# Masking one attention unit in three on GpSimd instead of TensorE (layer 0 of a four-layer gated cross-attention model)

## Chip, cores and metric

One core of a Trainium2 chip runs the whole program. The metric is the device time of one execution in microseconds (us). The kernel before takes 2589.16 us, the median of three runs (2585.77 to 2591.81).

## What is computed

Four layers, each a gated cross-attention and a gated feed-forward block, on 8 batches of 100 tokens of width 128, with a context of 1444 rows for each batch. The change touches the attention of layer 0 alone:

```python
# layer 0: B = 8, 100 queries, 1444 keys, H = 16 heads of 8
qh, kh, vh = heads(q @ Wq.T + bq), heads(k @ Wk.T + bk), heads(v @ Wv.T + bv)
attn = einsum('bhqc,bhkc->bhqk', qh, kh) * SCALE
attn = where(mask == 0, -inf, attn)      # mask: 1 x 1 x 100 x 1444, the same for all batches and heads
attn = softmax(attn, axis=-1)
out = einsum('bhqk,bhkc->bhqc', attn, vh) @ Wo.T + bo
```

The other layers have their own attentions and feed-forward blocks, and the diff does not touch them.

## The kernel before, in words

The keys of a batch are cut into 12 chunks of 121 rows (the last has 113). A chunk and half of the heads make a **unit**: 24 units for a batch, 192 in layer 0, and a unit's tile is 121 keys x 8 heads x 100 queries, 800 columns of float32. For unit u of batch b:

- TensorE writes the scores into a slot of PSUM (`scores`, in `attention` of the TensorE program). In layer 0 two matmuls with an identity as weights first put the mask there (0, or -1e30 where the key is masked; 400 columns each), and then four matmuls of 200 columns (queries and keys split into bf16 parts) add the scores.
- ScalarE takes the exponential of the slot into `P3` in SBUF, one of three buffers (L1198). Each exponential counts up one semaphore, on which TensorE waits.
- TensorE multiplies by the values (`weigh`: eight float32 matmuls of 100 columns, which the trace shows as 16 records).

Between these lie the "max" groups of the next batch: two matmuls of 361 columns, which VectorE reduces to each head's largest score (L1627, with the mask added from `mask_rows` in SBUF). They make the shift that every exponential needs. All of these share a ring of three PSUM slots of two banks each.

`attention_order` writes the order out by hand, and every engine's program walks the same list. `weigh` of unit u stands behind the scores of unit u+2 (`LAG = 2`). The max groups are dealt out four to three units, so that two of them stand before a unit with u % 3 == 0 and one before the others. They run a little over four units ahead, and in the last batch there are none left.

The keys of batch b+2 are projected at units 6 and 7 of batch b. GpSimd then has the only work it had in layer 0's loop, `split_keys`: it waits for ScalarE's copies, subtracts the first bf16 part from the keys (L1409), waits until ScalarE has rounded the rest (`parts`, L1167, which stands in ScalarE's order behind the exponential of unit 10), and subtracts again (L1411). In GpSimd's walk through the list both subtractions stand at the entry `("keys", b+2, 1)`, behind unit 7. This happens for b = 0 to 5; the first two batches' keys are split before the units begin.

At the start VectorE builds `maskb` from the integer mask that a DMA put into `ctxk` (L1561 to L1563).

All matmuls are issued through one helper, so the profile gives them line L596.

Of the kernel before, what the change touches and what calls it, by code (L numbers as in the profile page):

```python
# [11 lines left out]
I32 = mybir.dt.int32  # L12
# [36 lines left out]
def flamingo(nc, A, out):  # L49
    ctx = ExitStack()  # L50
    with ctx:
# [55 lines left out]
        def carve(off, shape):  # L107
            n = 1
            for s in shape[1:]:
                n *= s  # L110
            v = arena[0:shape[0], off:off + n]
            if len(shape) == 3:
                v = v.rearrange("p (a b) -> p a b", a=shape[1])
            if len(shape) == 4:
                v = v.rearrange("p (a b c) -> p a b c", a=shape[1], b=shape[2])
            return v, off + n
# [25 lines left out]
        hl_w, o = carve(o, [32, 2 * T // 2])  # L142
        high_w, o = carve(o, [32, T // 2])
        maskw, o = carve(o, [128, NCH * T // 2])
        mask_rows_w, o = carve(o, [T, S2 // 2])
        masked_w, o = carve(o, [T, S2 // 2])
        assert o <= 13 * 1600, o
# [86 lines left out]
        def bc(v, shape, at):  # L234
            return v.unsqueeze(at).broadcast_to(shape)
# [111 lines left out]

        def attention_order(layer):  # L350
            order, unweighed = [], []

            def weigh():
                order.append(("own_" * unweighed[0][0].startswith("own") + "weigh",) + unweighed.pop(0)[1:] + (None,))

            def exp(kind, j, u):
                order.append((kind, j, u, "act"))
                unweighed.append((kind, j, u))
                if len(unweighed) > LAG:
                    weigh()  # L360

            def use(kind, j, u, who):
                order.append((kind, j, u, who))

            order += [("keys", 0, 0, "act"), ("keys", 0, 1, "act")]
            if layer == 0:
                order += [("queries", 0, 0, None)]
            order += [("parts", 0, 0, None), ("values", 0, 0, "act"), ("values", 0, 1, "act")]
            if layer == 0:
                order += [("mask", 0, 0, "act"), ("mask", 0, 1, "act")]  # L370
            for m in range(MAXES):
                use("max", 0, m, "dve")
                if m == 12:
                    order += [("keys", 1, 0, "act"), ("keys", 1, 1, "act"), ("parts", 1, 0, None)]
            use("row", 0, 0, "dve")
            placed, taken = 0, layer + 1
            for j in range(B):
                for u in range(2 * NCH):
                    ahead = -(-4 * (2 * NCH * j + u + LEAD) // 3)
                    while placed < min(ahead, MAXES * (B - 1)):  # L380
                        use("max", placed // MAXES + 1, placed % MAXES, "dve")
                        placed += 1
                    exp("exp", j, u)
                    if layer == 1 and u in (0, 1):
                        use("own_max", j, u, "dve")
                    if layer == 1 and u == 4:
                        use("own_row", j, 0, "dve")
                    if layer == 1 and u in (11, 12):
                        exp("own_exp", j, u - 11)
                    if layer == 1 and u == 16:  # L390
                        use("own_sums", j, 0, None)
                    if j + 1 < B and u in (1, 2):
                        use("values", j + 1, u - 1, "act")
                    if j + 2 < B and u in (6, 7):
                        use("keys", j + 2, u - 6, "act")
                    if j + 2 < B and u == 10:
                        use("parts", j + 2, 0, None)
                    if j + 1 < B and u == 20:
                        use("row", j + 1, 0, "dve")
                    if j > 0 and u == LAG:  # L400
                        use("sums", j - 1, 0, None)
                    if j > 0 and u > LAG:
                        k, late_one = divmod(u - LAG - 1, 2)
                        if k < taken + 2:
                            use("taken" if late_one else "turned", j - 1, k, None)
            while unweighed:
                weigh()
            use("sums", B - 1, 0, None)
            for k in range(taken + 2):
                use("turned", B - 1, k, None)  # L410
                use("taken", B - 1, k, None)
            return order
# [181 lines left out]
        def _(pe):  # L594
# [21 lines left out]
            def attention(layer):  # L616
# [5 lines left out]
                G = layer + 1  # L622
                nf = G + 2

                def scores(s, r, kst, key0, q, rows, c):
                    if layer == 0:
                        for i in range(2):
                            mm(bank(2 * s + i, r, GROUP), identb[0:r, 0:r], bc(maskb[0:r, c, :], [r, 4, T], 1), stop=False)
                    for t, pair in enumerate(range(q[1], q[1] + 4)):
                        m = mm(bank(2 * s + t // 2, r, GROUP)[:, (t % 2) * 2 * T:(t % 2 + 1) * 2 * T],  # L630
                               kst[0:rows, pair, key0:key0 + r], q[0][0:rows, pair, :], start=layer == 1)
                    m.then_inc(ring.full, 1)

                def weigh(exp, at, b, u, start, stop):

                    c, hh = u // 2, u % 2
                    r = ROWS[c] if exp == "exp" else T
                    d = ring.probs(exp, b, u)
                    pe.wait_ge(ring.emptied["act"], ring.emptied_count(exp, b, u))
                    for par in range(2):  # L640
                        for t in range(4):
                            h = 8 * hh + 2 * t + par
                            k = (2 * t + par) * T
                            col = (2 * hh + par) * T

                            m = mm(psum[32 * t:32 * t + 9, at, col:col + T],
                                   Vo[0:r, b % 2, c, h, :] if exp == "exp" else own_Vo[0:r, h, :],
                                   P3[0:r, d % PROBS, k:k + T], start=start and par == 0, stop=stop)
                    m.then_inc(sem(p + "probs_used"), 1)

                for kind, b, u, who in ORDER[layer]:
# [54 lines left out]
                    elif kind == "exp":  # L706
                        if u == 0:
                            if layer == 1 and b == 0:
                                pe.wait_ge(sem("a1_ones_set"), 1)
                            pe.wait_ge(sem(p + "shift_placed_0"), 32 * (b + 1))  # L710
                        scores(s, ROWS[u // 2], stacks[b % 2], u // 2 * CK, (queries[b % 3], 4 * (u % 2)), SHIFT + 4, u // 2)
                    elif kind == "own_exp":
                        if u == 0:
                            pe.wait_ge(sem(p + "shift_placed_1"), 32 * (b + 1))
                        scores(s, T, own_keys_st, 0, (queries[b % 3], 4 * u), SHIFT + 8, None)
                    elif kind == "weigh":
                        if u == 0:

# [685 lines left out]
        def _(pool):  # L1404
# [29 lines left out]
            for layer in (0, 1):  # L1434
                ring = rings[layer]
                if layer == 1:

                    invert_roots()
                    pool.wait_ge(sem("ffn0_out"), 1)
                    pool.memset(kst_w[SHIFT:SHIFT + 4, 0:4 * BT], PAIR_OF_ONES).then_inc(sem("a1_ones_set"), 1)  # L1440
                    pool.wait_ge(sem("a1_ones_set"), 1)
                    invert_roots()
                for kind, b, u, who in ORDER[layer]:
                    if kind == "keys" and u == 1:
                        split_keys(layer, (ring.emptied["act"], ring.emptied_count("keys", b, 1)), b + 1)
                    if kind == "own_row":
                        if b > 0:
                            pool.wait_ge(sem("a1_probs_used"), ring.probs("own_exp", b - 1, 1) + 1)
                        pool.tensor_copy(own_Vo[0:T, :, 0:8], vs[:, b, :].rearrange("p (h d) -> p h d", h=H)
                                         ).then_inc(sem("a1_own_values_placed"), 1)  # L1450
# [59 lines left out]
        def _(dve):  # L1510
            own = [0]

            def link(i):

                own[0] += 1
                i.then_inc(sem("dve_step"), 1)
                dve.wait_ge(sem("dve_step"), own[0])
# [41 lines left out]
            def place_mask():  # L1559
              dve.wait_ge(sem("first_loaded"), FIRST_LOADS)  # L1560
              link(dve.memset(maskb, 0.0))  # L1561
              link(dve.tensor_scalar(maskb[0:CK, 0:NCH - 1, :], mi[0:CK, 0:NCH - 1, :], 0, OFF, ALU.is_equal, ALU.mult))
              link(dve.tensor_scalar(maskb[0:LAST, NCH - 1, :], mi[0:LAST, NCH - 1, :], 0, OFF, ALU.is_equal, ALU.mult))  # L1563

            def split(parts, src, rest):

# [799 lines left out]
```

## Time and profile before

| | |
|---|---|
| median of three runs | 2589.16 us |
| the profiled execution | 2588.99 us, its span 2587.2 us |
| layer 0's units | from 96 us to about 480 us of the span |
| one batch of layer 0 | 50.8 us (from one key split of GpSimd to the next) |
| VectorE, ScalarE busy, whole span | 60%, 46% |

A row of the timeline gives start, duration, engine, line, operation, output and input by the program's names, count, and in brackets how long the engine had been idle before it and what ended that. PE is TensorE, PEld its weight loads, DVE VectorE, ACT ScalarE, POOL GpSimd. The ends of matmuls are modelled and overlap, so the distance between two starts tells more than a duration.

### The profile page before, as it was taken

How to read it: one execution, taken by the hardware profiler on the slowest of the kernel's cores; microseconds unless marked ns; L12 is line 12 of the kernel's file. 1: busy time of each engine (PE TensorE's matmuls, PEld its weight loads, DVE VectorE, ACT ScalarE, POOL GpSimd, SP SyncE). 2: the span in 40 equal slices, each digit the busy share in tenths (PEclk: the TensorE clock that was granted, in tenths of full speed). 3: DMA queues.
4: the chain of work that ended last, by engine and by line, in shares of the span. 5: the costliest groups of instructions: out<-in, count | busy, mean ns of one | idle time of the engine just before them, and what ended most of it. 6: DMA issues, size and time to landing. Idle time of an engine off the chain costs nothing.

```text
span 2587.2 us, 44536 instructions
## 1 busy us (share of the span) xinstructions
PE 2151.9 (83%) x18344; PEld 1348.5 (52%) x18344; DVE 1562.2 (60%) x2322; ACT 1192.6 (46%) x2283; POOL 568.4 (22%) x201
## 2 busy tenths in 40 slices
PE   4799999747888896459999999999999997555488
PEld 2467666524656564234555555555555544333366
DVE  5665666345666673667686868686868473543421
ACT  1345554312555454136575656575757561111132
POOL 1100110011100010144444444444444230000000
PEclk7799999866999998578999999999999988576689
DMA  5445442033445430200000000000000000023100
GB/s 84 72 73 90 55 64 34 1 52 50 60 65 70 66 41 9 77 1 0 13 1 13 1 13 1 13 1 13 1 1 1 13 1 12 5 103 83 46 1 7
DMA packets 100209, 84.33 MB, mean 33 GB/s; under 512 B 43233, under 2 KB 95331, under 8 KB 99627
## 3 DMA queue, kind: packets, MB, share of 16 engines
q1 hardware_dynamic: 99146, 81.39, 18.4%
q8 instruction: 142, 2.33, 0.4%
q10 hardware_dynamic: 864, 0.15, 0.1%
q14 instruction: 57, 0.46, 0.1%
HBM read 41.78 MB, written 0.41 MB: 16 GB/s over the span
## 4 chain that ended last, share of the span: by engine, by line
PE 54%; DVE 24%; ACT 6%; issue 6%; DMA 5%; POOL 2%; SPq 1%; DVEq 0%; ACTq 0%; POOLq 0%
PE psum L596 52%; DVE M L1949 6%; DMA ctxT<-in_ctxT 4%; DVE n L1879 4%; DVE arena L1632 3%; ACT arena L1314 2%; DVE arena L1934 2%; POOL rk L1471 1%; DMA M<-arena 1%; ACT arena L1198 1%; DVE stat L1960 1%; ACT arena L1163 1%; ACT arena L1167 1%; DVE n L1880 1%; DVE M L1968 1%
## 5 line engine op out<-in xcount | busy, mean ns | idle before, releaser
L1198 ACT ACTIVATE arena<-psum 121x800 f32<-121x800 f32 (+2 forms) x400 | 334.8, 839 | 328.2 <-PE psum L596 324.4
L1471 POOL TENSOR_TENSOR rk<-n,exponents 121x16 f32<-121x16 f32 (+1 forms) x112 | 348.4, 3111 | 498.3 <-DVEq L1881 498.1
L1314 ACT ACTIVATE arena<-psum,rk 121x100 f32<-121x100 f32 (+2 forms) x1248 | 310.2, 362 | 70.8 <-POOL rk L1471 51.5
L1627 DVE CUSTOM_DVE_ANT_0 arena<-psum,arena 100x722 bf16<-100x722 f32 x256 | 225.3, 907 | 143.1 <-PE psum L596 137.9
L1632 DVE TENSOR_REDUCE arena<-psum 100x1 f32<-100x722 f32 x256 | 222.5, 904 | 146.3 <-PE psum L596 145.9
L596 PE MATMUL psum<-qeff,xkT 128*121 128x400 f32 (+2 forms) x832 | 299.4, 503 | 5.7 <-DVEq L1939 5.4
L596 PE MATMUL psum<-arena 121*9 121x100 f32 (+3 forms) x6928 | 282.5, 256 | 7.5 <-ACT arena L1390 4.8
L596 PE MATMUL psum<-late,xkT 128*121 128x512 f32 (+2 forms) x448 | 227.8, 634 | 6.0 <-DVEq L1939 2.7
L596 PEld LDWEIGHTS psum<-qeff,xkT 128*121 128x121 f32 (+2 forms) x832 | 149.8, 183 | 157.8 <-issue 115.5
L596 PEld LDWEIGHTS psum<-arena 121*9 121x9 f32 (+3 forms) x6928 | 180.6, 97 | 65.6 <-ACT arena L1390 9.3
L1983 DVE TENSOR_TENSOR arena<-arena,mB 121x1600 f32<-121x1600 f32 (+1 forms) x96 | 201.2, 2136 | 5.5 <-DVE xn L1893 1.7
L1339 ACT ACTIVATE arena<-arena,kbias 121x1600 f32<-121x1600 f32 (+1 forms) x88 | 142.8, 1627 | 131.1 <-DVE arena L1983 129.5
L1949 DVE SCALAR_TENSOR_TENSOR M<-arena,kbias,M 121x800 f32<-121x800 f32 (+1 forms) x176 | 180.7, 1062 | 19.0 <-DVE arena L1934 15.9
L1409 POOL TENSOR_TENSOR qeff<-Psum,arena 128x1444 f32<-128x1444 f32 x16 | 46.9, 2928 | 604.7 <-ACT arena L1163 604.7
L1879 DVE TENSOR_REDUCE n<-Psum 121x16 f32<-121x1024 f32 (+2 forms) x104 | 126.9, 1220 | 42.1 <-ACT Psum L1293 39.6
L596 PE MATMUL psum<-arena,M 96*100 96x361 bf16 (+1 forms) x480 | 112.5, 350 | 37.9 <-DMA arena<-arena 18.4
L596 PE MATMUL psum<-arena,ctxk 121*128 121x400 f32 (+2 forms) x480 | 133.2, 428 | 2.8 <-ACT arena L1332 1.9
L596 PEld LDWEIGHTS psum<-late,xkT 128*121 128x121 f32 (+2 forms) x448 | 82.9, 191 | 100.4 <-issue 91.6
L1420 POOL TENSOR_TENSOR stat<-stat,exponents 100x8 f32<-100x8 f32 x10 | 16.4, 1639 | 536.9 <-DVEq L1524 536.9
L1293 ACT ACTIVATE Psum<-psum 121x1024 f32<-121x1024 f32 (+2 forms) x104 | 111.0, 1068 | 20.8 <-PE psum L596 20.3
L596 PE MATMUL psum<-arena,identb 121*121 121x400 bf16 (+1 forms) x384 | 101.0, 344 | 8.4 <-DMA M<-arena 4.9
L596 PE MATMUL psum<-arena,ctxT 121*128 121x400 f32 (+1 forms) x288 | 106.5, 513 | 1.1 <-ACT arena L1339 1.1
(433 smaller groups left out, 3167.9 us busy)
## 6 DMA issues: line engine op xcount, KB each, us to landing
ctxT<-in_ctxT SPq DMA_DIRECT2D x25, 722.0 KB, 4.9
arena<-arena SPq DMA_DIRECT2D x48, 181.5 KB, 5.8
late<-arena SPq DMA_DIRECT2D x48, 181.5 KB, 5.9
arena<-arena SPq DMA_DIRECT2D x48, 179.5 KB, 7.3
late<-arena SPq DMA_DIRECT2D x48, 179.5 KB, 7.4
ctxk<-in_ctx SPq DMA_DIRECT2D x11, 665.5 KB
arena<-in_e_W SPq DMA_DIRECT2D x2, 2048.0 KB, 10.2
M<-arena SPq DMA_DIRECT2D x132, 12.5 KB
```

Of the source, the lines that this page charges most:

```text
L596: return pe.matmul(o, l, r, start=start, stop=stop, skip_group_check=True, **k)
L1198: act.activation(P3[0:r, d % PROBS, :].rearrange("p (a k) -> p a k", a=2), slot(s, r, GROUP), ACT.Exp).then_inc(ring.emptied["act"], 1)
L1293: act.activation(sq[0:rows[c], :].rearrange(pair, a=2), slot(ring.slot_of("norm", b, c), rows[c], BANK), ACT.Square).then_inc(ring.emptied ...
L1314: i = act.activation(S_all[0:r, c, h * T:(h + 1) * T], bank(2 * s + k // 4, r, GROUP)[:, (k % 4) * T:(k % 4 + 1) * T], ACT.Copy, scale=rk[ ...
L1339: act.activation(S_all[0:rows[c], c, :], S_all[0:rows[c], c, :], ACT.Exp, bias=kbias[0:rows[c], b, c:c + 1] if c < NCH else no_bias[0:T, 0 ...
L1471: pool.tensor_tensor(rk[0:r, at, :], n2[0:r, at, :], exponents[0:r, 0, :], ALU.pow).then_inc(sem("a2_norms_inverted"), 1)
L1627: i = dve.tensor_tensor_reduce(masked[:, n % 2, :, :], slot(s, T, KQ), mask_rows[:, k0:k0 + 2 * KQ].rearrange("p (a k) -> p a k", a=2), 1. ...
L1632: i = dve.tensor_reduce(top, slot(s, T, KQ), AX.XY, ALU.max)
L1879: link(dve.tensor_reduce(n2[0:r, at, :], squares[0:r, :].rearrange("p (h d) -> p h d", h=H), AX.X, ALU.add))
L1934: link(dve.tensor_tensor(mine.rearrange("p (h q) -> p h q", q=T), bank(2 * ring.slot_of("score", b, 2 * c) + 1, r, GROUP) .rearrange("p (h ...
L1949: i = dve.scalar_tensor_tensor(out=M[0:r, cols], in0=S_all[0:r, c, cols], scalar=bias, in1=M[0:r, cols], op0=ALU.add, op1=ALU.max)
L1983: dve.tensor_tensor(S_all[0:r, c, :], S_all[0:r, c, :], mB[0:r, :], ALU.subtract).then_inc(sem("a2_scores_shifted"), 1)
```

## The change

The units with u % 3 == 1 (1, 4, 7, ..., 22: eight for each batch, 64 in layer 0) get no mask matmuls; the first score matmul starts the accumulation. After the exponential, GpSimd multiplies the tile's 32-bit patterns, taken as int32, by `keep`, which holds 1, or 0 where the key is masked, and `weigh` of such a unit waits for GpSimd instead of for ScalarE. `keep` lies where the integer mask lies, and VectorE makes it in place at the start with two more instructions.

```diff
+        keep = ctxk[...][:, 0:NCH * T].bitcast(I32).rearrange("p (c q) -> p c q", c=NCH)
...
+        def masked_late(u):
+            return u % 3 == 1
+        lates = [(b, u) for b in range(B) for u in range(2 * NCH) if masked_late(u)]
 def attention_order(layer):
             def exp(kind, j, u):
                 order.append((kind, j, u, "act"))
+                if layer == 0 and masked_late(u):
+                    order.append(("keep", j, u, None))
                 unweighed.append((kind, j, u))
 # TensorE
-                def scores(s, r, kst, key0, q, rows, c):
-                    if layer == 0:
+                def scores(s, r, kst, key0, q, rows, c, with_mask):
+                    if with_mask:
                         for i in range(2):
                             mm(bank(2 * s + i, r, GROUP), identb[0:r, 0:r], bc(maskb[0:r, c, :], [r, 4, T], 1), stop=False)
...
-                               kst[0:rows, pair, key0:key0 + r], q[0][0:rows, pair, :], start=layer == 1)
+                               kst[0:rows, pair, key0:key0 + r], q[0][0:rows, pair, :], start=not with_mask)
 # weigh
-                    pe.wait_ge(ring.emptied["act"], ring.emptied_count(exp, b, u))
+                    if layer == 0 and masked_late(u):
+                        pe.wait_ge(sem("a0_probs_kept"), lates.index((b, u)) + 1)
+                    else:
+                        pe.wait_ge(ring.emptied["act"], ring.emptied_count(exp, b, u))
 # GpSimd, in its walk through ORDER[layer], behind the entry of split_keys
+                    if kind == "keep":
+                        r, c = ROWS[u // 2], u // 2
+                        d = ring.probs("exp", b, u)
+                        pool.wait_ge(ring.emptied["act"], ring.emptied_count("exp", b, u))
+                        v = P3[0:r, d % PROBS, :].bitcast(I32).rearrange("p (h q) -> p h q", h=8)
+                        pool.tensor_tensor(v, v, bc(keep[0:r, c, :], [r, 8, T], 1), ALU.mult
+                                           ).then_inc(sem("a0_probs_kept"), 1)
 # VectorE, place_mask
+              link(dve.tensor_scalar(keep[0:CK, 0:NCH - 1, :], mi[0:CK, 0:NCH - 1, :], 0, None, ALU.not_equal))
+              link(dve.tensor_scalar(keep[0:LAST, NCH - 1, :], mi[0:LAST, NCH - 1, :], 0, None, ALU.not_equal))
```

## Rows read from the trace of the kernel before

**Rows 1.** The page, busy time of the engines and their shares of the span
```profile
PE 2151.9 (83%) x18344; PEld 1348.5 (52%) x18344; DVE 1562.2 (60%) x2322; ACT 1192.6 (46%) x2283; POOL 568.4 (22%) x201
```

**Rows 2.** Busy time by stretch: length, PE, PEld, DVE, ACT, POOL, granted clock
```profile
100.00:440.00 340.00, 329.55 (x4278) 234.76 (x4276) 209.49 (x499) 173.71 (x216) 35.22 (x12) 1.00 0.42 65
```

**Rows 3.** Groups by shape, 75 to 480 us: the mask matmuls of 121 rows
```profile
L596 PE MATMUL psum<-arena,identb 121*121 121x400 bf16 x352 | 92.5, 344 | 6.9 <-DMA M<-arena 4.9
```

**Rows 4.** Timeline of batch 2, units 10 to 15, with the key split
```profile
222.35 0.84 ACT L1198 ACTIVATE arena<-psum 121x800 f32<-121x800 f32 x1 [0.90 <-PE psum L596]
223.09 1.39 ACT L1167 CAST arena<-qeff 128x1444 bf16<-128x1444 f32 x1
224.55 2.93 POOL L1411 TENSOR_TENSOR arena<-qeff,arena 128x1444 bf16<-128x1444 f32 x1 [2.95 <-ACT arena L1167]
226.09 0.54 PE L596 MATMUL psum<-arena 121*9 121x100 f32 x16
226.56 0.51 PE L596 MATMUL psum<-late,M 96*100 96x361 bf16 x2
226.91 0.50 PE L596 MATMUL psum<-arena,identb 121*121 121x400 bf16 x2
227.25 0.51 PE L596 MATMUL psum<-mB,arena 100*121 100x200 bf16 x4
...
227.80 0.84 ACT L1198 ACTIVATE arena<-psum 121x800 f32<-121x800 f32 x1 [0.76 <-PE psum L596]
...
231.19 0.54 PE L596 MATMUL psum<-arena 121*9 121x100 f32 x16
```

**Rows 5.** Timeline of GpSimd: second subtraction, first and last of six in the units
```profile
122.99 2.94 POOL L1411 TENSOR_TENSOR arena<-qeff,arena 128x1444 bf16<-128x1444 f32 x1 [2.53 <-ACT arena L1167]
...
376.88 2.94 POOL L1411 TENSOR_TENSOR arena<-qeff,arena 128x1444 bf16<-128x1444 f32 x1 [2.96 <-ACT arena L1167]
```

**Rows 6.** One line's instructions: ns shortest/median/longest, first and last start
```profile
L1409 POOL TENSOR_TENSOR qeff<-Psum,arena x16: 2914/2930/2938, 15.7 to 907.9; 128x1444 f32<-128x1444 f32 x16
L1456 POOL TENSOR_TENSOR ctxT<-ctxT,w_lnxg x3: 3418/4141/4148, 1075.2 to 1760.1; 128x1536 f32<-128x1536 f32 x3
L1627 DVE CUSTOM_DVE_ANT_0 arena<-psum,arena x233: 900/909/911, 74.7 to 439.4; 100x722 bf16<-100x722 f32 x117
```

**Rows 7.** Timeline of batch 7, where no max groups are left
```profile
445.00 0.84 ACT L1198 ACTIVATE arena<-psum 113x800 f32<-113x800 f32 x1 [0.46 <-PE psum L596]
...
447.50 0.54 PE L596 MATMUL psum<-arena 113*9 113x100 f32 x16
```

**Rows 8.** Timeline of TensorE in layer 1: long gaps, and work after one
```profile
637.84 2.74 PE L596 MATMUL psum<-ctxT,w_ka 128*128 128x361 f32 x4 [3.44 <-DMA ctxT<-in_ctxT]
...
746.02 0.86 PE L596 MATMUL psum<-arena 121*9 121x100 f32 x16
746.81 2.18 PE L596 MATMUL psum<-ctxT,w_ka 128*128 128x361 f32 x4
...
848.61 1.45 PE L596 MATMUL psum<-ctxT,w_ka 128*128 128x361 f32 x4 [2.75 <-DMA ctxT<-in_ctxT]
...
900.61 1.52 PE L596 MATMUL psum<-ctxT,w_ka 128*128 128x361 f32 x4 [3.34 <-DMA ctxT<-in_ctxT]
```

**Rows 9.** Busy time in 8 us behind such gaps; the granted clock stands third last
```profile
637.00:645.00 8.00, 7.16 (x52) 4.50 (x52) 1.53 (x2) 3.28 (x5) 0.00 (x0) 0.66 0.10 19
...
743.00:751.00 8.00, 7.07 (x55) 4.59 (x56) 2.05 (x3) 4.31 (x6) 0.28 (x1) 0.79 0.08 16
...
848.00:856.00 8.00, 6.33 (x61) 4.18 (x61) 2.55 (x4) 4.68 (x6) 1.02 (x1) 1.00 0.09 16
900.00:908.00 8.00, 6.91 (x54) 4.51 (x55) 2.05 (x3) 4.15 (x6) 0.11 (x1) 0.79 0.09 16
```

**Rows 10.** Timeline of the start, where VectorE builds the mask
```profile
31.49 0.59 PE L596 MATMUL psum<-identb,arena 121*100 121x121 bf16 x8
...
35.24 0.91 DVE L1597 MEMSET psum<- 128x1024 f32 x1 [7.24 <-ACT gates L1172]
```

More of the change, by code:

```diff
@@ L144, in flamingo @@
         maskw, o = carve(o, [128, NCH * T // 2])
+        keep = ctxk[:, :, :].rearrange("p c d -> p (c d)")[:, 0:NCH * T].bitcast(I32).rearrange("p (c q) -> p c q", c=NCH)
         mask_rows_w, o = carve(o, [T, S2 // 2])
@@ L710, in attention @@
                             pe.wait_ge(sem(p + "shift_placed_0"), 32 * (b + 1))
-                        scores(s, ROWS[u // 2], stacks[b % 2], u // 2 * CK, (queries[b % 3], 4 * (u % 2)), SHIFT + 4, u // 2)
+                        scores(s, ROWS[u // 2], stacks[b % 2], u // 2 * CK, (queries[b % 3], 4 * (u % 2)), SHIFT + 4, u // 2,
+                               layer == 0 and not masked_late(u))
                     elif kind == "own_exp":
@@ L714, in attention @@
                             pe.wait_ge(sem(p + "shift_placed_1"), 32 * (b + 1))
-                        scores(s, T, own_keys_st, 0, (queries[b % 3], 4 * u), SHIFT + 8, None)
+                        scores(s, T, own_keys_st, 0, (queries[b % 3], 4 * u), SHIFT + 8, None, False)
                     elif kind == "weigh":
```

## The prediction, made before the kernel was run

> **What bounds the kernel now.** First the page: TensorE is busy for 83% of the span, GpSimd for 22% [rows 1]. A share over the whole span says little here, so next come the stretches of layer 0. In its units TensorE is busy for 329.55 of 340 us at the full clock (1.00, 2.4 GHz), VectorE for 209.49, ScalarE for 173.71 and GpSimd for 35.22 [rows 2]. Layer 0 is bound by TensorE, so a matmul taken out there is time gained, unless what takes its place makes TensorE wait. GpSimd looks free, but what matters is when it is busy: all of its 12 instructions there are key splits, the second of each pair six times from 122.99 to 376.88 us [rows 5]. The timeline around one of them is what the sum hangs on [rows 4].
>
> **What is removed.** Two mask matmuls in each of 64 units, 128 of the 384 (352 of them with 121 rows [rows 3]). The 344 ns in that row are the latency of one; what a pair costs TensorE is the distance of starts. In unit 13 the mask starts at 226.91 and the scores at 227.25 [rows 4]: 0.34 us. No other wait should eat this: the ring's slots are wanted 0.34 us sooner, but in three units VectorE has only four reductions of 0.91 us [rows 6], 3.6 us, and three units take 5.10 us from the weighing of unit 10 to that of unit 13 [rows 4], 4.76 after the change. So 64 x 0.34 = **21.8 us removed**.
>
> **What GpSimd's multiply costs.** The form (int32, 121 x 800, in place, second operand broadcast) is not in the trace. Nearest are two float32 forms: the plain subtraction of 1444 columns, 2.93 us, and the in-place multiply by a broadcast row of 1536 columns, 3.418 us at its shortest and 4.141 us in the middle [rows 6]. By column these are 2.03, 2.23 and 2.70 ns, and for 800 columns 1.62, 1.78 and 2.16 us. The middle one has the form of the new instruction, so I take **1.8 us**. The long ones belong to layer 2. In layer 0 the subtraction lasts 2.914 to 2.938 us whether VectorE works or not, and VectorE's reductions 900 to 911 ns [rows 6], so I see no contention there. A float32 row need not hold for int32. I bound the cost by 0.9 us (half the value taken) and 2.93 us (the whole subtraction row).
>
> The Trainium skill has a rule that could speak against 1.8 us: "SBUF — State Buffer", section "Who interferes with whom", says that a VectorE instruction with two SBUF inputs keeps a GpSimd instruction that reads SBUF waiting, and that one with at most one SBUF input does not. Layer 0's reduction reads PSUM and one SBUF operand. By the rule it stays out of the way, and the trace agrees with its 2.914 to 2.938 us [rows 6]; were it otherwise, the 2.16 us above would hold.
>
> **Where the multiply is hidden.** `weigh` of the late unit stands two units behind it. In the ordinary case (unit 13) ScalarE starts at 227.80 and the weighing at 231.19 [rows 4]: 3.39 us. Needed are 0.84 (exponential) + 0.07 (ScalarE to GpSimd: the cast ends at 224.48, L1411 starts at 224.55 [rows 4]) + 1.8 + 0.15 (to TensorE, with its weight load; my estimate from that same 0.07 on both steps) = 2.86 us. It fits, with 0.53 us to spare. Queued behind the waiting `weigh` is all of TensorE's program, and behind that VectorE and ScalarE; behind GpSimd's multiply stands nothing but the next one, except at the split.
>
> **Where it is not hidden: unit 10.** GpSimd walks the list in order, so the multiply of unit 10 stands behind both subtractions of the key split, and the second of them waits for ScalarE's cast, which runs only after the exponential of unit 10 itself. From rows 4, counted from the start of that exponential (222.35): cast from 0.74 to 2.13, second subtraction from 2.20 to 5.13, multiply from about 5.18 to 6.98, weighing at 7.1. Before, it started at 226.09, which is 3.74. TensorE stands still for 7.1 - 3.74 = 3.4 us, in each of the six batches that split keys [rows 5]: 6 x 3.4 = **20.4 us added**. It does not win this back, since TensorE is what bounds the units after it too.
>
> **The last batch.** Without max groups a unit is short: from the exponential at 445.00 to its weighing at 447.50 there are 2.50 us [rows 7], against the 2.86 needed. That is 0.36 us of wait. There are nine late units in this stretch (22 of batch 6, and the eight of batch 7); two of them, 4 and 7, have by the order a transposition or the projection of the heads in between, which covers it. 7 x 0.36 = **2.5 us added**.
>
> **The clock.** A gap of 3.4 us in TensorE's work can cost more than itself. Layer 1 has six gaps of 2.75 to 3.44 us in front of a key projection (first, fifth and sixth in [rows 8]). In the 8 us behind them the granted clock is 0.66 once, 0.79 four times and 1.00 once (first, third, fifth and sixth of them in [rows 9]); 0.79 over 8 us is 3.4 us at half clock (1.2 GHz) and the rest at the full one. At half clock a `weigh` takes 0.79 us (746.02 to 746.81 [rows 8]) and at full 0.47 (226.09 to 226.56 [rows 4]), so 3.4 us give 2.0 us of work: about 1.4 to 1.5 us lost. Layer 0's gaps are as long, and the work around them is denser. I take five falls of six, 5 x 1.45 = **7.2 us added**; bounds are none and six with one twice as long (10 us).
>
> **The start.** Two more VectorE instructions in `place_mask`, of some 1.2 and 0.2 us. They stand ahead of the mask transpositions, which TensorE begins at 31.49. VectorE was done with the mask at 28.0 (35.24 less the 7.24 us that it then idled for the gates), so there are 3.5 us to spare for TensorE and 7.24 for VectorE [rows 10]. Hidden: 0. The 0.34 us by which unit 22 comes nearer to the next batch's shift DMA I also cost at nothing, since no wait for that DMA shows in layer 0 but in the first batch [rows 3].
>
> **The sum.** -21.8 + 20.4 + 2.5 + 7.2 = +8.3 us. On the profiled execution's 2588.99 us (which stands 0.2 us under the median) that gives **2597 us**.
>
> **The rivals.**
>
> *The clock holds.* TensorE is busy 97% in layer 0, more than around layer 1's gaps, and one of those six gaps had no fall either. Then -21.8 + 20.4 + 2.5 = +1.1: **2590 us**, not slower by what can be measured. It decides at whether fewer than two or three of the gaps bring a fall. Against it: five of six did.
>
> *The multiply is cheap.* At 0.9 us the weighing of unit 10 comes 2.5 us late instead of 3.4 (15 us), the last batch waits for nothing, and gaps this short bring perhaps one fall (1.5 us): -21.8 + 15 + 1.5 = -5.3: **2583.7 us**. For it: only that no row shows the integer form. Against it: every two-operand row of GpSimd costs 2.0 ns a column or more [rows 6].
>
> *The integer multiply is dear.* At 2.93 us the need is 3.99 us, above the 3.39 of an ordinary unit: 0.6 us in some 35 of the ordinary late units (21 us), 1.5 us in 7 of the last (10 us), 4.5 us at each of six unit 10s (27 us), and six falls (9 us): -21.8 + 67 = +45: **2634 us**. It decides from about 2.3 us on. In the Trainium skill "GPSIMD Engine Reference", section "When to use GPSIMD", says that the ordinary elementwise path computes in float32 and names the integer add as the exception; by that the float32 rows would hold for this multiply. No row here shows it.
>
> **Chances.** The sum as it stands 0.48, the clock holds 0.27, cheap 0.12, dear 0.13. The likeliest case by itself spans 2592 to 2603 (three to six falls, the multiply from 1.65 to 2.0 us, of which each 0.1 us is worth 0.6 us at unit 10 and 0.7 in the last batch). The range, with the clock rival below and a part of the dear one above, is 2585 to 2616; it leaves out the cheap case's lower half and most of the dear one. What a measurement of this kernel can tell from no change is about 0.2%, 5.2 us. Slower by more: 0.85 of the first case, a tenth of the second and all of the last, 0.57. Within: 0.31. Faster: 0.12, the cheap case with a little of the second.
>
> **What the new profile would show.** L596 matmuls with `identb` of 121 and 113 rows in layer 0: 256 instead of 384. A new GpSimd group of 64 with a mean near 1.8 us. In six batches, one idle of TensorE of about 3.3 us that ends with this group, some 4.7 us after ScalarE's cast began; every other wait for it under 0.5 us and only in the last batch. The clock of 100 to 440 us at 0.96 to 0.98 instead of 1.00. The time from one key split to the next: 50.8 us (253.89 for five [rows 5]) becomes about 52.7. I am wrong if the six idles are absent or much shorter, if ordinary units wait too, or if the clock stays at 1.00 in that stretch.

## The result

The changed kernel takes 2610.78 us (median of four runs, 2609.49 to 2612.81) against 2588.79 us (four runs) before: a ratio of 1.0086, with an interval of 1.0068 to 1.0103. It is 22 us slower. The forecast was 8 us slower, 2597 us. So the direction held and the size did not. The term that was furthest off is that of the clock.

The page of the changed kernel, busy time of the engines (answers [rows 1]):

```profile
PE 2149.5 (82%) x18216; PEld 1340.0 (51%) x18216; DVE 1566.1 (60%) x2324; ACT 1193.3 (46%) x2283; POOL 671.0 (26%) x265
```

TensorE has 128 matmuls fewer and GpSimd 64 instructions more, as the diff says. The busy time of the stretch of [rows 2], with its columns:

```profile
100.00:440.00 340.00, 308.19 (x3894) 215.47 (x3894) 196.88 (x469) 164.25 (x204) 115.15 (x63) 0.94 0.44 65
```

Groups by shape, 75 to 500 us, of the masks (answers [rows 3]) and of the multiply:

```profile
L604 PE MATMUL psum<-arena,identb 121*121 121x400 bf16 x240 | 64.9, 353 | 6.9 <-DMA M<-arena 4.9
...
L1463 POOL TENSOR_TENSOR arena<-arena,ctxk 121x800 int32<-121x800 int32 x56 | 89.8, 1604 | 226.4 <-ACT arena L1210 226.4
```

TensorE is busy for 308 us of 340 instead of 330, although it has less to do, and the granted clock fell from 1.00 to 0.94. The int32 multiply takes 1.604 us.

The key split of batch 2 in the timeline (answers [rows 4]; L1210 is the exponential, L1179 the cast, L1423 the second subtraction, L1463 the multiply):

```profile
228.33 0.84 ACT L1210 ACTIVATE arena<-psum 121x800 f32<-121x800 f32 x1 [0.56 <-PE psum L604]
...
229.06 1.39 ACT L1179 CAST arena<-qeff 128x1444 bf16<-128x1444 f32 x1
...
230.53 2.92 POOL L1423 TENSOR_TENSOR arena<-qeff,arena 128x1444 bf16<-128x1444 f32 x1 [2.61 <-ACT arena L1179]
...
231.63 0.51 PE L604 MATMUL psum<-mB,arena 100*121 100x200 bf16 x4
...
233.41 1.60 POOL L1463 TENSOR_TENSOR arena<-arena,ctxk 121x800 int32<-121x800 int32 x1
235.07 0.54 PE L604 MATMUL psum<-arena 121*9 121x100 f32 x16 [2.93 <-POOL arena L1463]
...
237.45 0.87 PE L604 MATMUL psum<-arena,identb 121*121 121x400 bf16 x2
238.12 0.87 PE L604 MATMUL psum<-mB,arena 100*121 100x200 bf16 x4
238.92 0.86 PE L604 MATMUL psum<-arena 121*9 121x100 f32 x16
```

This is the gap as it was worked out: the exponential of unit 10, then the cast, then the subtraction, then the multiply behind it, and TensorE idle for 2.93 us. What follows is the second half of the story. From 237.45 on the same matmuls that start 0.34 and 0.44 us apart at the full clock (226.91, 227.25, 227.69 in the timeline of before) start 0.67 and 0.80 us apart: the clock is at 1.2 GHz. In the other batches the fall can have set in earlier. Behind four of the six gaps the first weighing already takes 0.79 us to the next start (179.23 to 180.02 in batch 1), where behind this one it takes 0.47 (235.07 to 235.54).

The list of waits, 100 to 440 us, of TensorE and of its weight loads (who waited for whom, us in total, times, longest):

```profile
PEld psum L604 <- POOL arena L1463: 18.7, 6, 3.1
PE psum L604 <- POOL arena L1463: 17.6, 6, 2.9
```

Both rows are the same six gaps. Outside them no unit of that stretch waits for GpSimd.

From one key split to the next (columns as in [rows 2]; the five stretches of before last 50.35 to 50.78 us at a clock of 1.00):

```profile
116.39:169.15 52.76, 47.51 (x606) 33.18 (x610) 30.97 (x73) 25.92 (x32) 18.66 (x11) 0.97 0.50 82
169.15:224.98 55.83, 50.59 (x622) 35.23 (x626) 31.44 (x76) 26.11 (x32) 18.65 (x10) 0.91 0.44 65
224.98:278.15 53.17, 47.93 (x623) 33.58 (x626) 31.43 (x76) 26.11 (x32) 18.65 (x10) 0.97 0.49 74
278.15:332.67 54.52, 49.28 (x623) 34.37 (x626) 31.44 (x76) 26.09 (x32) 18.64 (x10) 0.94 0.47 59
332.67:387.25 54.58, 49.34 (x623) 34.40 (x626) 31.45 (x76) 26.31 (x34) 18.65 (x10) 0.94 0.44 59
```

Every stretch holds one gap of the same length. The last four also hold the same work (the first is 0.43 us shorter in the kernel before). These four differ by up to 2.7 us, and the longer ones are those with the lower clock.

### The profile page after: what moved, and what is told of

Same layout as the page of the kernel before. It is cut to its first block, busy times and chain, and to the rows that moved or that the text cites. A ratio compares the mean times of both kernels' runs of the same rounds, so it can differ in the third digit from the quotient of the medians.

```text
span 2607.7 us, 44346 instructions
## 1 busy us (share of the span) xinstructions
PE 2149.5 (82%) x18216; PEld 1340.0 (51%) x18216; DVE 1566.1 (60%) x2324; ACT 1193.3 (46%) x2283; POOL 671.0 (26%) x265
## 4 chain that ended last, share of the span: by engine, by line
PE 54%; DVE 24%; ACT 6%; issue 6%; DMA 5%; POOL 4%; SPq 1%; DVEq 0%; ACTq 0%; POOLq 0%
PE psum L604 51%; DVE M L1970 6%; DMA ctxT<-in_ctxT 4%; DVE n L1900 4%; DVE arena L1653 3%; ACT arena L1326 2%; DVE arena L1955 2%; POOL rk L1490 1%; DMA M<-arena 1%; POOL arena L1423 1%; DVE stat L1981 1%; ACT arena L1210 1%; ACT arena L1175 1%; ACT arena L1179 1%; DVE n L1901 1%
## 5 line engine op out<-in xcount | busy, mean ns | idle before, releaser
L1210 ACT ACTIVATE arena<-psum 121x800 f32<-121x800 f32 (+2 forms) x400 | 335.2, 840 | 344.0 <-PE psum L604 339.8
L1463 POOL TENSOR_TENSOR arena<-arena,ctxk 121x800 int32<-121x800 int32 x64 | 102.7, 1604 | 263.3 <-ACT arena L1210 263.3
```

Of the source, the lines that this page charges most:

```text
L1210: act.activation(P3[0:r, d % PROBS, :].rearrange("p (a k) -> p a k", a=2), slot(s, r, GROUP), ACT.Exp).then_inc(ring.emptied["act"], 1)
L1463: pool.tensor_tensor(v, v, bc(keep[0:r, c, :], [r, 8, T], 1), ALU.mult).then_inc(sem("a0_probs_kept"), 1)
```

## The experiments

All times are medians, and the kernel before is near 2588.5 us throughout. Ratios are to that kernel. The names at the head of each are those that the expectations use.

### e3_only_ten: only unit 10 of batches 0 to 5 is late

```diff
-        def masked_late(u):
-            return u % 3 == 1
+        def masked_late(b, u):
+            return u == 10 and b + 2 < B
```

> Only unit 10 of batches 0 to 5 is masked on GpSimd, six units in all. Theory (queue and clock): nearly nothing is saved (2 us) and the whole price is paid, 17.6 us of gaps and about 16 us of clock: 2620 us (2612 to 2625), clock of 100 to 440 us at 0.94 to 0.96. Rival (the clock costs next to nothing, the rest of the loss comes from the other 58 multiplies): 2604 us.

Measured: 2618.83 us, ratio 1.0118 (1.0101 to 1.0135). Six multiplies, out of 64, cost 30 us; the waits for them are 17.6 us in six, as in the changed kernel, and the clock of 100 to 440 us is 0.96. So the whole loss comes from unit 10, and the other 58 late units are a gain.

### e4_busy_gap: the gap filled with matmuls that nobody reads

```diff
                     if layer == 0 and masked_late(u):
+                        if u == 10 and b + 2 < B:
+                            for _ in range(48):
+                                mm(bank(6 + b % 2, CK, BANK)[:, GROUP:GROUP + T], identb[0:CK, 0:CK], maskb[0:CK, 0, :])
                         pe.wait_ge(sem("a0_probs_kept"), lates.index((b, u)) + 1)
```

> The changed kernel, but ahead of its wait at unit 10 of batches 0 to 5 TensorE issues 48 matmuls of 100 columns whose results are never read (into columns of a bank that nothing uses then). They fill the gap without shortening it. Theory (about half of the loss is the clock): the gaps stay lost, but the clock of 100 to 440 us goes back to 1.00 and the kernel takes 2595 us (2591 to 2600), 16 us less than the changed one. Rival (the gap alone costs, and the clock has no part): 2611 us as the changed one, or more if the 48 matmuls outlast the gap.

Measured: 2593.70 us (ten runs), ratio 1.0017 (1.0005 to 1.0029), 17 us less than the changed kernel with 288 matmuls more. The timeline of batch 2 of this kernel:

```profile
227.82 2.54 PE L604 MATMUL psum<-arena,identb 121*121 121x100 bf16 x42
...
230.59 0.55 PE L604 MATMUL psum<-arena 121*9 121x100 f32 x16 [0.23 <-POOL arena L1466]
```

Three of its stretches between key splits (columns as above):

```profile
168.81:220.50 51.69, 49.15 (x671) 35.45 (x674) 31.46 (x76) 26.11 (x32) 18.66 (x11) 1.00 0.48 71
220.50:272.16 51.66, 49.12 (x671) 35.44 (x674) 31.46 (x76) 26.10 (x32) 18.66 (x11) 1.00 0.50 77
...
323.85:375.55 51.70, 49.15 (x671) 35.45 (x674) 31.46 (x76) 26.31 (x34) 18.67 (x11) 1.00 0.47 63
```

The useful work waits just as long, but TensorE is not idle. All five stretches have the full clock; the first takes 51.26 us and the others 51.66 to 51.70. Against the changed kernel the stretches are 1.5, 2.8 and 4.1 us shorter where that one had a clock of 0.97, 0.94 and 0.91. This is the clock's price by itself. (This view begins at 228.0 us and so counts the last 42 of the 48 matmuls; the first of them starts at 227.49.)

### e1_not_ten and e2_split_behind: the gap taken away in two ways

The first leaves the mask of unit 10 with TensorE where keys are split:

```diff
+        def masked_late(b, u):
+            return u % 3 == 1 and not (u == 10 and b + 2 < B)
```

> Unit 10 of batches 0 to 5 keeps its mask matmuls; the other 58 late units stay with GpSimd. Theory (GpSimd's queue and the clock): the changed kernel loses 17.6 us in six gaps of 2.93 us and some 16 us to the clock that falls behind them, and both come from unit 10 alone; then no gap over 1 us is left behind a multiply, the clock of 100 to 440 us is 1.00, and 58 masks of 0.25 to 0.34 us less, with some 5 us of it lost to waits that come nearer, give 2573 us (2570 to 2578). Rival (the multiply itself is what costs, by its hand-overs or by slowing the other engines, in every late unit): the kernel stays near the changed one, above 2600 us. Rival (the removed masks bring next to nothing, as other waits take their place): 2587 to 2590 us.

The second keeps all 64 late units and moves GpSimd's second subtraction behind the multiply of unit 10:

```diff
             def split_keys(layer, copied, count):
                 ...
                 pool.tensor_tensor(kr, kf, kparts[:, 0, :], ALU.subtract).then_inc(sem(p + "keys_rest"), 1)
+            def split_rest(layer, count):
+                p = f"a{layer}_"
                 pool.wait_ge(sem(p + "key_parts_2"), count)
                 pool.tensor_tensor(kparts[:, 2, :], kr, kparts[:, 1, :], ALU.subtract
                                    ).then_inc(sem(p + "keys_split"), 1)
...
                 for kind, b, u, who in ORDER[layer]:
                     if kind == "keys" and u == 1:
                         split_keys(layer, (ring.emptied["act"], ring.emptied_count("keys", b, 1)), b + 1)
+                    if kind == "parts":
+                        split_rest(layer, b + 1)
```

> All 64 late units stay, but GpSimd's second subtraction of the key split moves behind the multiply of unit 10 in its program (to the entry of the list at which ScalarE rounds the keys). Theory (queue order): as the kernel without unit 10, with six masks more taken out: 2571 us (2568 to 2577), clock 1.00, no gap at unit 10; the subtraction starts some 0.4 us later than before and nobody waits for it. Rival (the multiply itself costs): above 2600 us. Rival (the later split delays the keys of batch b+2): waits of TensorE for the stacked keys, 2 to 5 us in each batch, 2585 us or more.

Measured: 2577.72 us, ratio 0.9951 (0.9934 to 0.9967), and 2576.30 us, ratio 0.9956 (0.9935 to 0.9977). Both beat the kernel before, so the idea of the change is sound, and what loses is the place of unit 10's multiply in GpSimd's queue. The timeline of e2_split_behind at unit 10 of batch 2:

```profile
218.24 1.60 POOL L1468 TENSOR_TENSOR arena<-arena,ctxk 121x800 int32<-121x800 int32 x1 [1.33 <-ACT arena L1210]
...
219.79 2.94 POOL L1426 TENSOR_TENSOR arena<-qeff,arena 128x1444 bf16<-128x1444 f32 x1
...
221.06 0.54 PE L604 MATMUL psum<-arena 121*9 121x100 f32 x16
```

The multiply is done 1.2 us before its weighing. But the gain is 12 us and not 21.8. From the first exponential to the last, layer 0's units take 363.8 us instead of 379.8: 16.0 us for 64 masks, 0.25 us each. Some 4 us more are lost behind layer 0, where nothing was changed; that difference stays open, as said below. Its waits, 100 to 440 us, show two places where TensorE's new time goes; before they were 1.7 us for ScalarE's key copy (7 times, longest 0.2) and 5.2 us for VectorE at the row (6 times, longest 0.9):

```profile
PE psum L716 <- DVEq L1637: 8.2, 7, 1.2
PE psum L604 <- ACT arena L1175: 3.7, 7, 0.6
```

### e7_six_of_eight: units 7 and 19 keep their masks

```diff
+        def masked_late(b, u):
+            return u % 3 == 1 and u not in (7, 19)
```

> As e2_split_behind, but units 7 and 19 keep their mask matmuls. In its trace TensorE waits longer than before at two places of each batch, by 0.34 us for ScalarE at the key projection behind unit 7 and by 0.30 us for VectorE's last maximum behind unit 19. Theory (those two masks were hidden already): the time stays, 2576 us (2573 to 2580). Rival (each removed mask is worth the same, and only less than 0.34 us): a quarter of the gain is lost, 2580 us or more.

Measured: 2575.40 us, ratio 0.9940 (0.9918 to 0.9961), no more than with all eight. The medians could hide a microsecond or two, but the traces agree: from the second key split on, one batch takes 48.7 us in both. So the masks of units 7 and 19 were worth nothing. Unit 7's stands in front of the key projection, where TensorE waits for ScalarE anyway, 0.2 us before and 0.6 after. Unit 19's is not hidden in that way, as the expectation has it. Its scores stand ahead of the last max group (247.15 and 248.11 in the changed kernel), so VectorE's work behind that group comes sooner too, and what was won is lost there. The groups by shape, 96 to 480 us, of VectorE's copy behind a batch's last maximum, first of the kernel before:

```profile
L1606 DVE COPY arena<-arena 100x16 f32<-100x16 f32 x7 | 1.2, 175 | 0.2
```

then of the changed kernel:

```profile
L1627 DVE COPY arena<-arena 100x16 f32<-100x16 f32 x7 | 3.3, 465 | 0.2
```

The 16-column copy takes 0.29 us longer, and it starts while GpSimd multiplies unit 19 (248.66 to 250.26 in the changed kernel, the copy at 249.84). TensorE waits behind it for the row: 1.2 us instead of 0.9. With unit 19's mask back on TensorE the copy takes 176 ns again in this kernel, and 175 in e9 below.

### e5_short_gap and e8_half_ten: how long a gap the clock bears

The first is the kernel before with a wait in the same place and no multiply; the second halves the multiply of e3_only_ten.

```diff
+                    if layer == 0 and u == 10 and b + 2 < B:
+                        pe.wait_ge(sem("a0_keys_split"), b + 3)
```

> The kernel before, with all its mask matmuls and no multiply; only the weighing of unit 10 in batches 0 to 5 also waits for the second subtraction of the key split. By the rows of before that comes 1.5 us after the weighing was due: a gap of about half the length. If the clock falls behind every gap: 9 us of gaps and some 15 us of clock, 2612 us. If it falls only behind long ones: 2597 us (2595 to 2600), clock of 100 to 440 us at 1.00.

```diff
 # e8_half_ten, on top of e3_only_ten; TensorE masks the second bank
-                        v = P3[0:r, d % PROBS, :].bitcast(I32).rearrange("p (h q) -> p h q", h=8)
+                        v = P3[0:r, d % PROBS, 0:GROUP].bitcast(I32).rearrange("p (h q) -> p h q", h=4)
```

> As e3_only_ten, but GpSimd multiplies only the first 400 of unit 10's 800 columns, and TensorE masks the other bank. The multiply takes 0.8 us less, so the gap should be 2.1 us instead of 2.93. If the clock falls behind every such gap: 12.7 us of gaps and some 12 us of clock, 2612 us. If 2.1 us is too short for it: 2600 us, clock at 1.00.

Measured: 2604.90 us, ratio 1.0063 (1.0042 to 1.0085), with gaps of 1.46 us; and 2610.20 us, ratio 1.0077 (1.0048 to 1.0105), with gaps of 2.22 us. Between key splits of e5_short_gap:

```profile
169.84:222.16 52.32, 49.17 (x639) 34.94 (x642) 31.26 (x76) 26.11 (x32) 5.86 (x2) 1.00 0.45 70
222.16:276.01 53.85, 50.70 (x639) 35.80 (x642) 31.25 (x76) 26.10 (x32) 5.87 (x2) 0.97 0.46 73
```

and of e8_half_ten:

```profile
225.11:279.56 54.45, 50.55 (x638) 35.71 (x641) 31.27 (x76) 26.10 (x32) 6.72 (x4) 0.97 0.46 71
```

With 1.46 us three of six gaps brought a fall and three did not. Two of the falls lie between splits (0.97 each, 1.5 us longer than the neighbours without one), the third behind the last split (0.97 from 382.15 to 435). With 2.22 us each of the five stretches between splits shows 0.97. So for e8 the reading "behind every such gap" holds (2612 us expected). For e5 neither reading does, 2612 or 2597 us: the short gap costs clock half the time.

### e6_two_in_three, e9_no_19_20 and e10_no_20: more masks, and the place where GpSimd and VectorE meet

```diff
 # all three with the split of e2_split_behind
+        def masked_late(b, u):                # e6
+            return u % 3 == 1 or (u % 3 == 2 and not (u in (8, 11) and b + 2 < B))
 # e9: the same, and u not in (7, 19, 20);   e10: the same, and u != 20
```

> The split order of e2_split_behind, and the units with u % 3 == 2 late as well (but 8 and 11 in the batches that split keys): 52 more masks go. Theory (TensorE's time is what counts, as long as GpSimd keeps up: 14 to 16 multiplies of 1.6 us and 5.9 us of splits in some 46 us): with a fifth to a quarter of the masks falling on waits, 13 us less than e2_split_behind, 2563 us (2559 to 2568). Rival (GpSimd falls behind, since two multiplies and their hand-overs in three units leave 1 us): gaps behind the multiply around the split, 2575 us or more.

Measured: 2590.09 us, ratio 1.0010 (0.9999 to 1.0022). The gain of e2_split_behind is gone. That is neither the theory nor the rival as written, since TensorE waits for no multiply around the split. VectorE's timeline of batch 2 at the end of its maxima:

```profile
233.83 0.19 DVE L1631 TENSOR_REDUCE arena<-arena 100x16 f32<-100x32 f32 x1
234.05 0.46 DVE L1632 COPY arena<-arena 100x16 f32<-100x16 f32 x1
234.54 1.53 DVE L1635 TENSOR_SCALAR arena<-arena 100x32 f32<-100x32 f32 x1
236.11 0.19 DVE L1636 TENSOR_TENSOR arena<-arena 100x32 f32<-100x32 f32 x1
...
236.87 0.25 DVE L1672 CAST arena<-psum 32x100 bf16<-32x100 f32 x1 [0.57 <-PE psum L716]
```

and GpSimd's and TensorE's in the same place:

```profile
232.88 3.16 POOL L1468 TENSOR_TENSOR arena<-arena,ctxk 121x800 int32<-121x800 int32 x2 [1.41 <-ACT arena L1210]
...
236.50 0.33 PE L716 MATMUL psum<-ident,arena 100*32 100x100 f32 x1 [2.85 <-DVEq L1637]
```

GpSimd's two multiplies run from 232.88 to 236.04. The copy ends where the first is over, the scaling of 32 columns (0.18 us elsewhere) where the second is, and the reduction ahead of them, which also falls into the first multiply, is not delayed. TensorE waits 2.85 us for the row, and the clock of 100 to 440 us is 0.94 again.

> As e6_two_in_three, but units 7, 19 and 20 keep their mask matmuls. In e6's trace VectorE's copy and scaling of 16 and 32 columns behind the last maximum of a batch take 0.46 and 1.53 us instead of 0.18 and 0.18, while GpSimd multiplies units 19 and 20; TensorE then waits 2.9 us for the row, and the clock falls behind it. Theory (that contention and its clock falls are all that was wrong with two in three): the two take 0.18 us again, TensorE's wait for the row is 0.9 us, the clock of 100 to 440 us 1.00, and five more masks a batch at 0.34 us give 13 us less than e2_split_behind: 2563 us (2560 to 2567). Rival (GpSimd's load of 13 multiplies a batch loses it elsewhere, or VectorE becomes the bound): 2572 us or more.

> As e6_two_in_three, but unit 20 alone keeps its mask matmuls; 7 and 19 stay late. If the long scaling of e6 came from the multiply of unit 20 alone: copy 0.46, scaling 0.18 us, the wait for the row 1.2 us, and within 3 us of e9_no_19_20. If unit 19's multiply is enough for it, the scaling stays above 1 us and the time near 2590 us.

Measured: e9_no_19_20 2561.58 us, ratio 0.9893 (0.9871 to 0.9915); e10_no_20 2569.06 us, ratio 0.9931 (0.9911 to 0.9950). The groups of the two small instructions, 96 to 470 us, in e9_no_19_20:

```profile
L1635 DVE TENSOR_SCALAR arena<-arena 100x32 f32<-100x32 f32 x7 | 1.3, 182 | 0.2
L1632 DVE COPY arena<-arena 100x16 f32<-100x16 f32 x7 | 1.2, 175 | 0.2
```

and in e10_no_20:

```profile
L1632 DVE COPY arena<-arena 100x16 f32<-100x16 f32 x7 | 3.2, 462 | 0.2
L1635 DVE TENSOR_SCALAR arena<-arena 100x32 f32<-100x32 f32 x7 | 1.3, 182 | 0.2
```

As expected, unit 20's multiply holds the scaling and unit 19's the copy, each by itself. In both kernels the clock of 100 to 440 us is 1.00. By its median e9_no_19_20 beats the kernel before by 27 us and the changed one by 49. The 7.5 us between the two medians, where 3 at most were expected, are more than their traces show: from the second key split on both take 47.0 to 47.1 us a batch, and their runs overlap (2555.54 to 2571.90 and 2566.96 to 2572.55). Which of the two is the faster is not shown.

## Why the prediction was right and where it was wrong

By its own steps:

- **GpSimd's multiply**, 1.8 us from the broadcast row [rows 6]: 1.604 us, just under the plain subtraction's 1.62. The broadcast row was the wrong neighbour, the bounds held, and int32 cost nothing extra, so the "dear" rival fell.
- **The gap at unit 10**, 3.4 us in six batches: 2.93 us in six batches, 17.6 us for 20.4. The mechanism is as worked out; 0.2 us of the miss is the multiply. The experiments e1 and e2 take the gap away and the loss with it; e3 keeps only the gap and keeps the loss.
- **Masks removed**, 21.8 us, "no other wait should eat this": 16.0 us in e2, with the last batch in it, where 21.8 less 2.5 was predicted. I had checked the ring's slots only. Unit 7's mask was hidden behind ScalarE's key copy. Unit 19's gain is used up by the contention, which lengthens the wait for the row by 0.30 us.
- **Contention**, costed at nothing: I looked at the large reduction alone. It has one SBUF operand and is indeed untouched (0.91 us at 243.75 in the changed kernel, beside a multiply that starts at the same time), but the short copy and scaling behind it read and write SBUF alone. The page cited in the prediction, the Trainium skill's "SBUF — State Buffer", says in the same section, "Who interferes with whom", that `copy` and `tensor_scalar` can take the port pair shared with GpSimd, and that the one that comes second waits for the whole of the other's instruction. The traces agree: copy 0.175 to 0.465 us, scaling 0.18 to 1.53 us, each released when a multiply ended. I read the sentences on one and two operands and not the one on copies; the one on a single SBUF operand is limited there to instructions outside the modes that use both ports, which the prediction left out.
- **The last batch**, 2.5 us of waiting: three units take 3.64 us there against 3.90 before (exponentials at 482.65 and 486.29), so the waits leave 0.25 of the 0.34 us. That is 2.3 us won in nine units where 3.1 less 2.5 was predicted. Behind the last exponential TensorE then waits 0.84 us for the last multiply; the prediction had said under 0.5 us for every wait but those at unit 10.
- **The clock**, 7.2 us: this is the term that was mis-sized. Five falls of 1.45 us were counted. All six gaps brought one, and the price of one was 1.5 us only in the mildest: 2.8 and 4.1 us in others. Layer 0's units take 397.3 us in the changed kernel and 382.1 in e4_busy_gap, so the clock cost **15.2 us**, twice the term and over its upper bound of 10. The clock of 100 to 440 us was 0.94 where 0.96 to 0.98 was predicted, and a batch took 54.2 us on average, where 52.7 was. The evidence of [rows 8, 9] was right in kind. The bound, one fall of twice the length, rested on one such case in six and allowed none longer.
- **The start**: the first exponential comes at 96.27 us for 97.63. Hidden, as said.

With the measured terms, layer 0 is -16.0 + 17.6 + 15.2 = +16.8 us, 8.5 more than the sum of the prediction: 8.0 by the clock, 3.3 by the masks with the last batch, less 2.8 by the shorter gaps. Its units take 17.5 us longer. The profiled span grew by 20.5, which is 17.5, less 1.4 for the earlier start, and 4.4 behind layer 0; the medians grew by 22. From the last exponential of layer 0 to the end, the profile of before took 2109.7 us and the changed one 2114.1. Of these 4.4 us, 0.7 are the wait for the last multiply. In the seven other kernels in which unit 23 keeps its mask the same part took 2111.0 to 2116.9, in e5_short_gap, which has nothing of the change, 2114.3. (In e6, e9 and e10 unit 23 waits for GpSimd too, and it took 2117.5 to 2120.4.) That the rest is scatter, and before's profile the shortest, is my reading and not shown.

The rival "the clock holds" is what e4_busy_gap built, and it came out at 2593.7 us where 2590 was said for it. In the changed kernel itself it fell, as all six gaps brought a fall. The "cheap" rival fell with the multiply's 1.6 us.

## What to carry over

Before giving an idle engine an instruction that the busiest engine will soon wait for, find what already stands in its queue at that moment: GpSimd had 35 us of work in 340, and one entry in the wrong order cost more than 128 matmuls gave. Where a fix is a reordering, try it before dropping the idea: with the second subtraction moved behind unit 10's multiply the same 64 multiplies win 12 us, and 92 of them, kept clear of VectorE's short copy and scaling, win 27. Count what a removed instruction gives only after looking at every wait behind it, not the most frequent one.

## What the hardware showed that I had not expected

- A gap of 1.46 us in dense TensorE work cost the full clock in three of six cases (1.5 us each), gaps of 2.22 and 2.93 us in every stretch looked at. Beyond itself, the gap of 2.93 us cost 1.5 to 4.1 us. In e3_only_ten, with the same gaps and more matmuls behind them, four of five stretches had the mild fall (0.97) and one the longer (0.94). In both kernels each longer fall had set in by the end of its gap, but so had one mild one (in e3, 236.52 to 237.31 for the first weighing, in the stretch 226.44 to 281.38 at 0.97). Why the changed kernel has the longer ones more often stays open.
- Matmuls whose results nobody reads hold the clock: 288 of them, in six gaps of 2.93 us, made the changed kernel 17 us faster.
- A multiply of int32 patterns on GpSimd runs at the speed of the float32 subtraction: 1.604 us for 800 columns and 2.93 us for 1444, both 2.0 ns a column.
- A VectorE copy of 16 columns went from 0.175 to 0.46 us and a scaling of 32 columns from 0.18 to 1.53 us when they started during a GpSimd multiply of 1.6 us. Each ended within 0.05 us of the end of a multiply.
